# Cutting the pairwise-product stage of a recommendation tower into smaller blocks, and moving transposes and dense products between them

**Profiler page.** The page is one execution under the profiler, slowest core; times in us unless marked ns, Lnnn a source line. Parts: engine busy times, 40 slices in busy tenths (PEclk is TensorE's granted clock), DMA queues, the critical chain, the costliest instruction groups (busy, mean ns, idle before and its releaser), DMA issues.

```text
span 105.9 us, 3592 instructions
## 1 busy us (share of the span) xinstructions
PE 99.7 (94%) x1529; PEld 79.7 (75%) x1529; DVE 76.7 (72%) x228; ACT 57.4 (54%) x84; POOL 64.0 (60%) x71
## 2 busy tenths in 40 slices
PE   4979999999999999999999789999999999999992
PEld 4956457756686888786867588899788979997990
DVE  4097999999999999999980057999896970147111
ACT  4076798999999999999806220111521047102120
POOL 2777777777777777777777777777777710000000
PEclk9999999999999999999999999999999999999999
DMA  1699999676573999512112222222212210000000
GB/s 35 210 332 357 398 380 327 173 267 210 161 274 71 326 348 263 162 50 59 50 50 50 56 63 65 56 51 56 56 50 56 63 42 0 6 6 0 6 0 1
DMA packets 6350, 13.73 MB, mean 130 GB/s; under 512 B 1886, under 2 KB 3038, under 8 KB 6334
## 3 DMA queue, kind: packets, MB, share of 16 engines
q1 hardware_dynamic: 4286, 9.30, 26.0%
q0 software_dynamic: 2048, 4.20, 14.3%
HBM read 13.49 MB, written 0.00 MB: 127 GB/s over the span
## 4 chain that ended last, share of the span: by engine, by line
PE 84%; DMA 6%; DVE 3%; issue 2%; SPq 2%; ACT 1%
PE work_ps L270 21%; PE work_ps L271 18%; PE gram_ps L301 12%; PE work_ps L337 10%; PE work_ps L350 7%; DMA table<-tbl 6%; PE rows_ps L283 6%; PE work_ps L328 4%; PE work_ps L312 2%; PE work_ps L357 2%; DVE gram L531 1%; ACT table_hi L412 1%; SPq L202 1%; SPq L191 1%; PE work_ps L363 1%
## 5 line engine op out<-in xcount | busy, mean ns | idle before, releaser
L239 POOL DMA_INDIRECT rows<-tbl,ids_sb x64 | 63.3, 988 | 20.5 <-issue 19.2
L521 DVE TENSOR_SCALAR hot<-hot_ids_sb,row_no 128x512 fp32r<-128x512 int16 x73 | 36.4, 500 | 2.6 <-DMA hot_ids_sb<-hot_ids 2.6
L270 PE MATMUL work_ps<-hot,table_hi 128*128 128x512 f32 x73 | 31.8, 436 | 0.8 <-DVE table_lo L511 0.7
L271 PE MATMUL work_ps<-hot,table_lo 128*128 128x512 f32 x73 | 28.8, 394 | 0.0
L511 DVE TENSOR_TENSOR table_lo<-table,table_hi 128x128 fp32r<-128x128 f32 (+1 forms) x83 | 23.1, 288 | 0.8 <-ACT table_hi L412 0.7
L270 PEld LDWEIGHTS work_ps<-hot,table_hi 128*128 128x128 f32 x73 | 13.7, 187 | 11.4 <-DVE hot L521 7.6
L412 ACT CAST table_hi<-table 128x1280 fp32r<-128x1280 f32 (+2 forms) x11 | 11.7, 1064 | 6.0 <-DMA table<-tbl 5.9
L271 PEld LDWEIGHTS work_ps<-hot,table_lo 128*128 128x128 f32 x73 | 13.8, 189 | 1.5
L301 PE MATMUL gram_ps<-feat 128*32 128x26 f32 x1024 | 13.2, 194 | 1.6 <-issue 1.1
L301 PEld LDWEIGHTS gram_ps<-feat 128*32 128x32 f32 x1024 | 11.1, 109 | 4.0 <-issue 2.7
L453 ACT COPY feat<-rows_ps 128x512 f32<-128x512 f32 x14 | 10.0, 722 | 6.6 <-PE rows_ps L283 6.5
(11 more groups left out here) (36 smaller groups left out, 82.3 us busy)
## 6 DMA issues: line engine op xcount, KB each, us to landing
table<-tbl SPq DMA_DIRECT2D x5, 640.0 KB, 4.0
table<-tbl SPq DMA_DIRECT2D x4, 512.0 KB, 8.1
rows<-tbl,ids_sb POOLq DMA_INDIRECT x64, 3.6
hot_ids_sb<-hot_ids SPq DMA_DIRECT2D x1, 768.0 KB, 10.2
w1p<-w_pairs SPq DMA_DIRECT2D x1, 702.0 KB
table<-tbl SPq DMA_DIRECT2D x2, 256.0 KB, 4.3
w1d<-w_dense SPq DMA_DIRECT2D x1, 512.0 KB
w_sb<-w SPq DMA_DIRECT2D x1, 512.0 KB, 8.6
```

The source lines that it names most:

```text
L239: nc.gpsimd.indirect_dma_start(rows[:, t, c - GATHER0, :], None, tables[f - 1], bass.IndirectOffsetOnAxis(ap=ids_sb[:, t, f - 1:f], axis=0 ...
L270: nc.tensor.matmul(hot_ps[:, q % 4, :], table_hi[:, q % HI_RING, k, :], moving, start=k == 0, stop=False)
L271: nc.tensor.matmul(hot_ps[:, q % 4, :], table_lo[:, q % LO_RING, k, :], moving, start=False, stop=k == chunks(q) - 1).then_inc(hot_used, 1)
L521: nc.vector.tensor_scalar(hot[:, n % HOT_RING, :], hot_ids_sb[:, q, :], row_no[:, counts.index(chunks(q)), k:k + 1], None, ALU.is_equal).t ...
```

**Old kernel.**

- time, median of 3 runs: 107.97 us (107.19 to 108.77)
- time of the profiled execution: 107.77 us
- its span: 105.9 us
- busy share: TensorE, VectorE, ScalarE, GpSimd: 94%, 72%, 54%, 60%
- share of TensorE in the chain that ended last: 84%
- gram of tile 0: first product, packing begins: 56.41, 62.07 us
- gram of tile 2, second half: begins, packing begins: 81.93, 84.14 us
- activation of m = 3 of tile 1 begins (VectorE): 82.04 us
- transpose of the packed pairs of tile 2 begins: 86.07 us

**Computes.**

```python
e = jnp.stack([tbl_0[ids[:, 0]], ..., tbl_25[ids[:, 25]]], axis=1)      # (512, 26, 128)
combined = jnp.concatenate([dense[:, None, :], e], axis=1)              # (512, 27, 128)
interactions = jnp.einsum('bfd,bgd->bfg', combined, combined)
iu0, iu1 = np.triu_indices(27, k=1)
z = jnp.concatenate([dense, interactions[:, iu0, iu1]], axis=1)         # 128 + 351
h = jnp.concatenate([z, dense], axis=1)                                 # 607
h = jnp.maximum(h @ W_top1 + b_top1, 0.0)                               # 512
h = jnp.maximum(h @ W_top2 + b_top2, 0.0)                               # 256
y = h @ W_top3                                                          # 1
```

**Patch.** The gram of tile 0 is done in quarters instead of halves. Between the quarters stand the row groups (1, 3), (2, 0) and (2, 1) and, with (2, 0), the two dense products of tile 0; before, (1, 3) stood between the halves, (2, 0) and the dense products behind the gram, and (2, 1) in tile 1, between the second layer of tile 0 and `turn_pairs(1)`. The filler transposes behind the gram are 13 instead of 10. The other grams are in thirds (11, 11 and 10 steps): the third part m = 3 of the first layer now stands behind the second third, where before m = 2 and m = 3 stood together between the halves. ScalarE keeps the moved groups in the same order.

```diff
-MID_FILL = [(1, 3)]
-FILL = [([(2, 0)], [], []), ([(2, 1)], [(2, 3)], []), ([(3, 1)], [(3, 2)], [(3, 3)]), ([], [], [])]
+MID_FILL = [[(1, 3)], [(2, 0)], [(2, 1)]]
+FILL = [([], [], []), ([], [(2, 3)], []), ([(3, 1)], [(3, 2)], [(3, 3)]), ([], [], [])]
...
-WARM_UP, WARM_PACK, WARM_PAIRS = 28, 10, 7
-GRAM_BLOCKS = [(0, 16), (16, 32)]
+WARM_UP, WARM_PACK, WARM_PAIRS = 28, 13, 7
+
+FIRST_GRAM = [(0, 8), (8, 16), (16, 24), (24, 32)]
+GRAM_PARTS = [(0, 11), (11, 22), (22, 32)]
...
-            gram_products(0, *GRAM_BLOCKS[0])
-            turn_rows(MID_FILL)
-            gram_products(0, *GRAM_BLOCKS[1])
-            turn_rows(FILL[0][0])
+            gram_products(0, *FIRST_GRAM[0])
+            turn_rows(MID_FILL[0])
+            gram_products(0, *FIRST_GRAM[1])
+            turn_rows(MID_FILL[1])
             layer1_dense(0, 0)
             layer1_dense(0, 1)
+            gram_products(0, *FIRST_GRAM[2])
+            turn_rows(MID_FILL[2])
+            gram_products(0, *FIRST_GRAM[3])
+            turn_rows(FILL[0][0])
             keep_warm(WARM_PACK)
             turn_pairs(0)
...
-                gram_products(t, *GRAM_BLOCKS[0])
+                gram_products(t, *GRAM_PARTS[0])
                 layer1(t - 1, 2)
+                gram_products(t, *GRAM_PARTS[1])
                 layer1(t - 1, 3)
-                gram_products(t, *GRAM_BLOCKS[1])
+                gram_products(t, *GRAM_PARTS[2])
                 layer2(t - 1)
...
-            keep_rows(MID_FILL)
+            keep_rows(MID_FILL[0])
+            keep_rows(MID_FILL[1])
+            keep_rows(MID_FILL[2])
```

**Predicted.** TensorE was taken to bound the kernel from 56 us, with VectorE's packing as a gate. The terms 0.8 + 0.75 + 0.6 + 0.2 - 0.3 made it about 2 us slower: 109.9 us, range 108.2 to 111.2.

**Outcome.** The kernel now needs 3.8% more time.

The changed kernel takes 112.02 us (median of 4 executions, 111.55 to 112.34) against 107.73 us (107.19 to 108.77): a ratio of 1.0383, 95% interval 1.0291 to 1.0475. The profiled execution's span grew from 105.9 to 110.5 us.

What follows compares the result with a forecast made beforehand.

Steps and rivals of the forecast that it cites:

- The packing gate: Tiles 1 and 2: a later m = 3 delays VectorE's chain and the packing, 0.75 us and about 0.6 us.
- The stall on issue: Grams: quarters should remove tile 0's 1.05 us stall; shorter issue stalls inside the grams give back some 0.3 us.
- the term of 0.75 us: Tile 1: m = 3 some 0.7 us later plus a break; VectorE's chain and packing slip 0.7 to 0.8 us.
- where 0.2 was: Tile 3: no block transposes, so only one more break in the gram, 0.2 us slower.
- Tile 0: Tile 0: (2, 0), (2, 1), dense products ahead of the gram's end and two more breaks; net about 0.8 us later.
- The moved row group: Tile 1: dropping (2, 1), 0.60 us, saves nothing, since TensorE then waits for the packing.

**Why the prediction missed the range.**

The forecast was 109.9 us in a range of 108.2 to 111.2; the kernel took 112.02 us. The direction and one of its two main reasons, the later packing, were right; the size was not.

The main cause is the cutting of the grams of tiles 1 to 3 in thirds, with m = 3 of the first layer behind the second third: alone it took the kernel before from about 107.8 to 111.20 us (ratio 1.0314), while the quarters with all that was moved in tile 0 alone took 107.97 us (ratio 1.0022, interval 0.9976 to 1.0067). The two parts alone come to about 3.5 us of the 4.3 us; together they have the larger stall in tile 1, 1.08 us where the thirds alone have 0.51 us. The thirds act in two ways, which meet in the packing, VectorE's reordering of the gram's result that the transpose of the pairs waits for.

- **The packing gate was forecast, and holds.** The step said that a later activation of m = 3 pushes VectorE's four block transposes, and the packing behind them, by about 0.75 us in tile 1 and 0.6 us in tile 2. In the traces of both kernels the packing of tile 1 follows that activation by 2.1 us (70.61 to 72.71 before, 73.14 to 75.21 after). In tile 2, where no long stall came, the stretch from tile 1's transpose of pairs to tile 2's grew by 0.85 us. With the block transposes done earlier, in idle time of VectorE, and nothing else changed, the kernel took 109.89 us instead of 112.02; tiles 1 and 2 gave back 0.97 and 0.85 us.
- **The stall on issue is the step that failed.** The prediction took the stall of 1.05 us in tile 0 for an effect of long unbroken runs of tiny products, which smaller blocks would end, and put down a gain of 0.3 us for tiles 1 to 3. Instead TensorE's waits on issue inside the grams grew from 1.1 to 2.3 us: the stall in tile 0 shrank to 0.38 us (with the quarters alone it was gone), but 1.08 us came in tile 1 and 0.79 us in tile 3, where the kernel before had waits of under 0.1 us each. All the long stalls lie at places in the stream of instructions that are 192 or 193 beyond a multiple of 256. The 256 places ahead of tile 1's held both m = 2 and m = 3 of the first layer before and took 3.6 us; with m = 3 moved behind the second third they are nearly all gram, took 2.5 us, and TensorE ran into the stall. With the stream shifted by fewer fillers at the start, the same second thirds ran through, and tiles 1 and 3 took 1.33 and 0.72 us less.
- **The two add up in tile 1.** The activation of m = 3 came 1.80 us later, counted from tile 0's transpose of pairs: 8.41 us after it (64.73 to 73.14) against 6.61 (64.00 to 70.61). Of that 1.08 us is the stall and 0.72 us the later place, which is what the term of 0.75 us had said. So the stretch between the transposes of tiles 0 and 1 grew by 1.77 us where 0.75 was forecast, and that between those of tiles 2 and 3 by 1.19 us where 0.2 was: 0.79 us of stall, and 0.4 us for breaks and what else came with them.
- **Tile 0 was put too high.** The step forecast 0.8 us later. The products and transposes put ahead of the gram's end cost 1.1 us and not 1.9: with the quarters alone the gram took 5.67 us (56.15 to 61.82) against 5.64 with the stall of 1.05. So the stretch from the start of tile 0's gram to its transpose of pairs came out even. In the changed kernel's trace it was 0.54 us longer, with a stall of 0.38 us left. By luck this term, too high by about 0.3 us, hid a part of what the others had too low.
- **The moved row group saved nothing in tile 1, as forecast:** TensorE waited 0.92 us for the packing where row group (2, 1) had stood.

Shifting the stream with fewer and wider fillers at the start and moving the block transposes together gave 109.76 us (1.0164), and 1.7 us of stalls came up at other places. So the gate's share, about 2.1 us, is shown by time (1.8 us in the trace, tiles 1 and 2); the stalls' share is read from traces, 1.3 us to 2.0 us in tiles 1 and 3, and its exact size stays open.

**What to carry to other kernels.**

Where an engine works in program order, look at what stands between an operand's arrival and the gate: four block transposes that were in time at first cost about 2 us when their trigger came later. Before small matmuls are cut or moved, count the instructions: where stalls on issue lie at a fixed step of the stream, look at what fills each step. Other work laid into it shortened or ended the stall (tile 0, 1.05 us to 0.38 us or none), other work taken out of it brought one on (tile 1, 1.08 us), and any instruction added ahead moves what lies where.

**What the runs showed of the hardware.**

The traces fit a stream of TensorE that comes in pieces of 256 instructions. All twelve stalls inside a gram with weight loads over 0.42 us apart, in six kernels, lie at 192 or 193 beyond a multiple of 256. The section on DMA queues of the changed kernel's profile has the transfers:

```profile
q8 instruction: 12, 0.20, 0.7%
```

Twelve packets, 0.20 MB: 16 KB each. In the changed kernel one of them began at 69.13 us and took 1.28 us, and the stall in tile 1 ended at 71.70, 1.3 us behind its end; all twelve stalls ended 1.3 to 1.6 us behind the end of such a packet. A third of the gram has 88 matmul records and as many weight loads, which took 0.9 to 1.5 us without a long stall, so that a piece that is mostly gram is soon used up: the one before that stall lasted 2.5 us (67.88 to 70.42). The pieces that stalled began 3.2 to 4.0 us behind the piece before. The Trainium skill's page "Runtime: NRT & Kernel Launch", section "Instruction fetch mechanics", says that instruction memory is refilled in blocks of 16 KiB, 256 instructions, by a DMA queue of the sequencer's own while the current block runs; the trace agrees, with 16 KB a packet and stalls at places that are, to within one, multiples of 256 apart. The same section of the Trainium skill has the cost of crossing a block as mostly hidden; of the ten crossings from 56 us on in the changed kernel seven show no such stall, but three, in streams of tiny products, took 0.38 to 1.08 us each, and for these the measurement decides.
